# An eight-deep ring of expert weights that shares its memory with the scan's buffers

## The edit

The weight ring becomes eight deep and is allocated ahead of the first block. The scan's buffers `b_all`, `scan_in`, `state`, `state_c`, `dt_ring`, `dtu`, `u2`, `gt` and `turn_a` become views of it. Six experts' weights are issued when the last batch's last gate is done, and two behind the last shared-weight load. In the second block the rows ring stays four deep, each load of rows for expert e from 4 to 27 is followed by the weights of expert e + 4, and the results' ring goes from two to four.

```diff
+            ex_w = stack.enter_context(nc.sbuf_tensor("ex_w", [P, N_W, WCOLS], F32))
+        def load_expert(sp, e, j):
+            sp.dma_start(ex_w[:, j, :], expert_w[bass.ts(e, P), :]).then_inc(w_in[j], 16)
...
-            b_all = sb("b_all", [P, NS, T])
-            scan_in = sb("scan_in", [P, N_DBU, T])
+            b_all = scan_sb(NS, T)
+            scan_in = scan_sb(N_DBU, T)
...
                 def load_shared(b):
                     for f in range(KF):
+                        if f == 2 and b == B - 1:
+                            sp.wait_ge(*done("y_gate", B - 1, CH - 1))
+                            for e in range(N_EARLY):
+                                load_expert(sp, e, e)
...
                         load_shared(phase - 1)
                         load_down(phase - 1)
+                        if phase == B:
+                            for e in range(N_EARLY, N_W):
+                                load_expert(sp, e, e)
...
-N_W, N_X = 4, 2
+N_W, N_R, N_X, N_O = 8, 4, 2, 4
+N_EARLY, AHEAD_W = 6, 4
...
         def load(e, j, again, left):
-            if again:
-                sp.wait_ge(down, e - N_W + 1)
-                sp.wait_ge(ids, e - N_W + 1)
-            sp.dma_start(rows[:, j, :], rows_dram[bass.ts(e, CAP), :]).then_inc(r_in[j], 16)
-            sp.dma_start(wts[:, j, :], expert_w[bass.ts(e, P), :]).then_inc(w_in[j], 16)
-        all_experts(sp, load)
+            if again or j >= N_R:
+                sp.wait_ge(down, e - N_R + 1)
+                sp.wait_ge(ids, e - N_R + 1)
+            sp.dma_start(rows[:, j % N_R, :], rows_dram[bass.ts(e, CAP), :]).then_inc(r_in[j % N_R], 16)
+            if (again or j >= N_W - AHEAD_W) and left >= AHEAD_W:
+                load_expert(sp, e + AHEAD_W, (j + AHEAD_W) % N_W)
+        for e in range(E):
+            load(e, e % N_W, e >= N_W, E - 1 - e)
...
         def copy_out(e, i, again):
             dve.wait_ge(down, e + 1)
             if again:
-                dve.wait_ge(added, 16 * (e - N_X + 1))
-            V.tensor_copy(ob[:, i, :], down_ps[i][:, :]).then_inc(down_copy, 1)
+                dve.wait_ge(added, 16 * (e - N_O + 1))
+            V.tensor_copy(ob[:, i, :], down_ps[i % N_X][:, :]).then_inc(down_copy, 1)
```

## The computation

```python
def _L0_ffn_ref(hidden_states, ...):           # 4 x 512 tokens of 512
    x = hidden_states.reshape(-1, h)
    topk_idx, topk_w = _gate(x, gate_w, gate_bias)
    out = _moe(x, topk_idx, topk_w, w1, w2, w3)
    shared = jax.nn.silu(x @ shared_gate) * (x @ shared_up) @ shared_down
    return (out + shared).reshape(b, s, h)

def _moe(x, topk_idx, topk_w, w1, w2, w3):     # E, K, CAP = 32, 4, 128
    ...
    buf = jnp.zeros((E, CAP, H), x.dtype).at[flat_e, slot].set(x_rep, mode='drop')
    h = jax.nn.silu(jnp.einsum('ech,ehf->ecf', buf, w1)) * jnp.einsum('ech,ehf->ecf', buf, w3)
    ob = jnp.einsum('ecf,efh->ech', h, w2)
    ...
    return (y.reshape(n, K, H) * topk_w[:, :, None]).sum(1)

x = x + attention(layernorm(x))
x = x + state_space_scan(ctx_1024, layernorm(x))
x = x + _L0_ffn_ref(layernorm(x), ...)
```

## Baseline

| what | us |
|---|---|
| median of three runs | 1255.49 |
| profiled execution, its time | 1257.63 |
| profiled execution, its span | 1255.7 |
| PE, DVE, POOL, ACT busy over the span | 940.4, 828.5, 564.6, 439.6 |
| wait for `ex_w` ahead of the gate and up products | 2.9 |
| SyncE issues the third shared-weight block of the last batch | 948.35 |
| 32 loads of `ex_w`, median from issue to landing | 8.7 |

### Its profile

One profiled execution on the slowest core, in us unless ns is written; L12 is line 12 of the kernel. 1 busy time (PEld: TensorE's weight loads), 2 busy tenths in 40 slices (PEclk: granted clock), 3 DMA queues, 4 the chain that ended last, 5 costly groups with the idle time before them and its releaser, 6 DMA issues. The chain is left out here.

```text
span 1255.7 us, 11854 instructions
## 1 busy us (share of the span) xinstructions
PE 940.4 (75%) x3258; PEld 505.4 (40%) x3258; DVE 828.5 (66%) x1481; ACT 439.6 (35%) x757; POOL 564.6 (45%) x514
## 2 busy tenths in 40 slices
PE   3378667677787796769689777879669698888883
PEld 1144334434353453435345444534453244333431
DVE  4428888877999987789898778799835132222221
ACT  3435346444544434445453444323320021111110
POOL 0433457654454786444478744448802211111112
PEclk8657665766787886588898658889559798888897
DMA  3450001000020220002011200011101598888883
GB/s 114 144 208 1 17 1 44 24 0 1 0 68 17 77 96 30 1 1 68 17 51 37 80 1 1 18 34 46 45 1 56 197 325 288 267 268 269 270 273 44
DMA packets 35706, 109.83 MB, mean 87 GB/s; under 512 B 7200, under 2 KB 7904, under 8 KB 31552
## 3 DMA queue, kind: packets, MB, share of 16 engines
q1 hardware_dynamic: 25920, 97.79, 21.2%
q0 software_dynamic: 9728, 11.37, 5.2%
HBM read 84.67 MB, written 38.80 MB: 98 GB/s over the span
## 5 line engine op out<-in xcount | busy, mean ns | idle before, releaser
L598 POOL TENSOR_TENSOR scan_in<-dtu,b_all 128x512 f32<-128x512 f32 x256 | 340.6, 1331 | 336.6 <-DVE state L1130 333.2
L1130 DVE TENSOR_TENSOR_SCAN state<-bank,scan_in 128x512 f32<-128x512 f32 x256 | 311.8, 1218 | 23.1 <-ACT bank L803 6.5
L1320 PE MATMUL bank<-bc_parts,cb 96*128 96x512 bf16 x256 | 125.8, 492 | 183.3 <-DVE state_c L1118 182.5
L803 ACT ACTIVATE bank<-dt_ring,a_neg 128x512 f32<-128x512 f32 x256 | 175.1, 689 | 160.1 <-DVE state L1130 159.9
L1328 PE MATMUL bank<-cf,state_c 128*128 128x128 f32 x1024 | 209.0, 342 | 0.5 <-DVE state_c L1118 0.5
L1328 PEld LDWEIGHTS bank<-cf,state_c 128*128 128x128 f32 x1024 | 170.9, 180 | 47.6 <-issue 36.2
L1118 DVE TENSOR_TENSOR state_c<-state,bank 128x512 f32<-128x512 f32 x256 | 171.4, 670 | 0.1
L1320 PEld LDWEIGHTS bank<-bc_parts,cb 96*128 96x128 bf16 x256 | 26.5, 104 | 304.3 <-DVE state_c L1118 286.2
L1546 POOL DMA_INDIRECT out<-ex_out,ex_token x32 | 49.5, 1545 | 215.7 <-DVE ex_out L1533 171.1
L1443 PE MATMUL ex_bank<-ex_w,ex_rowsT 128*128 128x512 f32 x256 | 132.6, 645 | 3.7 <-DMA ex_w<-expert_w 2.9
L1290 PE MATMUL bank<-xT,shw 128*128 128x512 f32 x256 | 131.4, 648 | 1.5 <-DMA shw<-shared_w 1.5
(11 more groups left out here) (173 smaller groups left out, 1225.3 us busy)
## 6 DMA issues: line engine op xcount, KB each, us to landing
ex_w<-expert_w SPq DMA_DIRECT2D x32, 1536.0 KB, 8.7
shw<-shared_w SPq DMA_DIRECT2D x24, 512.0 KB, 4.0
rows_dram<-rowx SPq DMA_DIRECT2D x1, 8448.0 KB, 28.5
ex_rows<-rows_dram SPq DMA_DIRECT2D x32, 264.0 KB, 4.8
xr<-x_in SPq DMA_DIRECT2D x16, 256.0 KB, 2.7
base<-x_in SPq DMA_DIRECT2D x4, 1024.0 KB, 5.5
out<-base SPq DMA_DIRECT2D x16, 256.0 KB
xr<-ctx_t SPq DMA_DIRECT2D x4, 512.0 KB, 5.5
```

Of the source, the lines that this page charges most:

```text
L598: nc.gpsimd.tensor_tensor(scan_in[:, k % N_DBU, :], dtu[:, c, :], b_all[:, n, :], ALU.mult).then_inc(S["scan_in"], 1)
L803: nc.scalar.activation(decay_ps[k % N_DA][:, :], dt_of(b, c), ACT.Exp, scale=a_neg[:, c, n:n + 1]).then_inc(S["decay"], 1)
L1130: V.tensor_tensor_scan(state[:, k % N_H, :], decay_ps[k % N_DA][:, :], scan_in[:, k % N_DBU, :], 0.0, ALU.mult, ALU.add).then_inc(S["scan" ...
L1320: MM(cb_ps[k % N_CB][:, :], pick[:, NS + n:NS + n + 1].to_broadcast([96, P]), bc_parts[:, b % 2, :], start=True, stop=True).then_inc(S["c_ ...
```

## A guess before measuring

The prediction took a string of 32 scatter-adds into `out`, made long by weight loads beside them, as the bound, not TensorE. It summed 1255.5 - 9 - 2.9 = 1243.6 us and predicted 1243 us, range 1231 to 1250.

## Timing with the edit

The kernel now needs 1.7% less time.

The kernel after takes 1234.37 us (median of four runs, 1233.06 to 1238.12), the kernel before beside it 1255.82 us: a ratio of 0.9834, 95% interval 0.9805 to 0.9862, so 21.4 us less.

What follows compares the result with a forecast made beforehand.

Steps and rivals of the forecast that it cites:

- The main cause: Expert stage: four fewer weight loads beside the string of 32 scatter-adds, at 2.24 us a load, save 9 us.
- The start: Start of the expert stage: the first expert finds its weights in place, saving the 2.9 us TensorE waited for them.
- The early loads' room: Between last gate and next shared-weight load: six early loads, 9.4 MB at some 420 GB/s, take 22 us and should fit.
- the price of the loads that remain: Expert stage: 24 loads remain beside scatters, priced at 2.24 us each; the deeper output ring does not shorten the chain.
- TensorE six experts ahead: Expert stage, slower case: TensorE asks for weights faster, the first 18 scatters carry loads, about 1267 us; slower by over 0.5%: 0.04.

## Review

### Why the prediction was right in direction and short in size

**The main cause, right.** The forecast was that the expert stage is a string of 32 scatter-adds, made long by the weight loads beside them, and that the change takes loads out of their way. The main cause of the 21.4 us gained is this: eight weight loads now precede the first scatter where four did, so four fewer run beside scatters, and the first expert finds its weights in place. With the first eight loads put back into the second block the kernel took 1248.69 us against 1234.37, so the early loads are the larger part. With the early loads and the ring of results kept at two, the kernel took 1242.74 us and the chain from first to last scatter was 224.0 us against 233.8 in the kernel before: 9.8 us less, where the forecast had 4 x 2.24 = 9. That weight loads make scatters long is shown by leaving them out: without those of the second block, but for one partition of 128, the kernel took 1201.6 us, no scatter took over 5.1 us, and the chain fell from 215.6 to 179.2 us. The kernel before with its last four loads left out took 1248.54 us against 1257.8.

The Trainium skill, in "DMA: Bandwidth & Descriptors" (Queues, rings and completion order), says that each DMA engine takes turns between the queues for which it has work, a packet at a time. The traces agree as far as they go: a scatter's packets are in the software queue (1584 from 1060 to 1140 us in the kernel after) and those of the weight loads in the hardware queue (3299 with the rows), and a scatter took at most 5.1 us without weight loads and up to 11.6 beside them. The turns themselves are seen in no trace here.

**The start, right.** Weights in place were to save the 2.9 us that TensorE waited for them. From the last gate to the first scatter the time fell from 95.2 to 92.6 us, and with the early loads put back into the second block it was 96.0. The three other kernels with early loads took 92.5 to 93.3 us, the two others without them 95.3 and 95.4.

**The early loads' room, right.** Six loads were to fit between the last gate and the next shared-weight load. That load still comes 29.22 us after the gate (29.23 before), and the six transfers were over by about 940 us, some 24 us after the first was issued at 916.51; the forecast had 22.

**The size, wrong: the price of the loads that remain.** The sum left 24 loads at 2.24 us each, and said that a deeper ring of results does not shorten a chain of scatters. So it put the effect of that ring at nothing. The ring did shorten the chain: the loads that remained cost 1.88 us each, and 24 x 0.36 = 9 us is the difference between 1243 and 1234. The time lies inside the range because the range was wide enough, not because a step of the forecast foresaw this. With the ring put back to two the price was 2.23 and the chain 8.4 us longer; with the ring alone made four deep in the kernel before, that kernel took 1251.18 us against 1257.8, 0.15 to 0.68% less by the interval. So the ring of results is the second cause; that it matters is shown by these runs, its size only roughly. How it works stays open. In one landing read from each trace, VectorE with two results copies one before it finishes the next expert's hidden layer, and the load behind it comes 8.8 us after the landing rather than 5.8. From 1060 to 1140 us the DMA engines were busy 83% of the time rather than 92%, which may be the cause of the faster chain or only its trace.

**TensorE six experts ahead, wrong.** The forecast's way to a slower end, about 1267 us, took TensorE to be up to six experts ahead of the scatters and weight loads to pile up on the first 18 of them. The ring of token numbers stayed at four, and VectorE waits at the token cast until the scatter four experts back has landed (125.0 us in all, in 26 waits). The pile of loads that this was to bring did not come: no scatter in the kernel after took over 9.4 us, where 11.6 was seen before.

**A later explanation was not borne out.** With a ring of two results loads come in fours with pauses, and this was held to be the reason for the higher price. Held to one load a landing, with a ring of two results, the kernel took 1259.82 us and a load cost 2.87 us, more than in fours. That wait also issued loads later, up to 3.7 us behind their rows, so the run does not price even spacing alone.

### What to carry to other kernels

When a chain of small transfers sets the end, price the large transfers beside it from the trace: the stretch with loads against the stretch without, divided by the loads. That price can itself change with the kernel: here it fell from 2.26 to 1.88 us. Loads that can be issued in an earlier stage whose DMA engines stand idle save that price. And look at what releases each load: a buffer that seems to have nothing to do with it, such as a ring of results that VectorE waits for ahead of other work, can delay it. Here the kernels with the shallower ring also had the dearer loads, and loads held back so that one came to each link cost more than loads issued at once.

### What was not expected of the hardware

Spreading the weight loads evenly, one to a scatter, and issuing them up to 3.7 us behind their rows, was the worst of the orders run here: scatters then took 7.0 us in the median, against 5.1 with loads in fours and the same ring, and the chain was 239.4 us against 224.0.

The scan block, the same work in all kernels, put its last gate anywhere between 915.0 and 921.0 us in eight profiles. So a difference of 3 us ahead of the changed stage is no evidence for the change.

TensorE's granted clock followed the waits: its mean was 0.98 in the kernel after from 1060 to 1140 us and 0.88 before. After 5.46 us of idling (kernel after, ring of two) four products took 3.62 us at a granted clock of 0.50, the level of 1.2 GHz; at 1.00, 2.4 GHz, they took 1.88. On the way from a landing to the next load that is 1.7 us.
